# Two-band expert tiles, and bursts of matmuls in the first steps

## The diff under test

The first 25 expert tiles stay as they were. The last 14 become 11 tiles, each of two bands of 64 rows, and each band has an expert of its own: 25 + 22 = 47 picks instead of 39. In such a tile the token band is the stationary operand of the first layer (64 columns of the array for each band) and 512 columns of the weights move; the hidden values come out with tokens on the partitions, DVE adds the bias rows, TensorE turns them back with eight transposes, and ACT applies the relu. ACT also copies the second band's second-layer weights (128 x 2048) into a buffer of their own. Two 1 MB weight loads and two 5 KB bias rows, each spread over 64 partitions, are loaded for a tile. At the start, the 56 matmuls on ones become 44, and 30 and 36 more are issued at the end of the score work of the steps -2 and -1. At step -2 the queries are turned after the scores, and in the steps below 0 the maximum is turned after the queries. GpSimd fills the padding and row numbers at step 0 instead of at once.

```diff
-TILES = TOK // P + E - 1
+FULL = TOK // P - E + 1
+BAND = 64
+BANDS = P // BAND
+MIXED = -(-((TOK - FULL * P) // BAND + E - 1) // BANDS)
+TILES = FULL + MIXED
+PICKS = FULL + BANDS * MIXED
...
+        w1_more = sb("w1_more", [P, KC, F], F32)
+        w1_bands = [[w1_now[1], w1_more], [w1_now[2], w1_now[0]]]
+        w2_now = sb("w2_now", [P, 2, F], F32)
+        t_bias = [sb(f"t_bias{i}", [P, F + D], F32) for i in range(2)]
+        hid_rows = [p_t[:, H // 2 * i:H // 2 * i + H // 2, :].rearrange("p h t -> p (h t)") for i in range(2)]
...
-        WARM_UP = 56
+        WARM_UP = {FIRST: 44, -2: 30, -1: 36}
...
-                    if i >= FULL_TILES:
+                    if i < FULL:
+                        first = sp.value_load(tile_row[0:1, i:i + 1], min_val=0, max_val=SPARE)
+                        sp.dma_start(t_in[i % 4][:, :], routed[bass.ds(first, P), :]).then_inc(t_loaded[i % 4], 16)
+                    else:
                         sp.wait_ge(pads_out, 16 * E)
                         sp.wait_ge(spare_written, 16)
-                    first = sp.value_load(tile_row[0:1, i:i + 1], min_val=0, max_val=SPARE)
-                    sp.dma_start(t_in[i % 4][:, :], routed[bass.ds(first, P), :]).then_inc(t_loaded[i % 4], 16)
+                        for j in range(BANDS):
+                            n = band_pick(i, j)
+                            first = sp.value_load(tile_row[0:1, n:n + 1], min_val=0, max_val=SPARE)
+                            sp.dma_start(t_in[i % 4][band(j), :], routed[bass.ds(first, BAND), :]).then_inc(t_loaded[i % 4], 16)
...
+                if s.has_mixed(-2):
+                    i = s.tile(-2)
+                    m = mixed_at(i)
+                    for j in range(BANDS):
+                        n = band_pick(i, j)
+                        if m == 0:
+                            sp.wait_ge(hid_done, 2 * (i - 2))
+                        elif m == 1:
+                            sp.wait_ge(hid_done, 2 * (i - 2 + j))
+                        else:
+                            sp.wait_ge(rows_done, 2 * (m - 1))
+                        e = sp.value_load(tile_expert[0:1, n:n + 1], min_val=0, max_val=E - 1)
+                        sp.dma_start(w1_bands[m % 2][j][:, :, :].rearrange("p k f -> p (k f)"),
+                                     w1_rows[bass.ds(e, 1)].rearrange("a p f -> (a p) f")).then_inc(w1_bands_in[m % 2], 16)
...
             pool.wait_ge(cst_in, 16)
-            pool.wait_ge(number_set, 5)
-            pool.memset(pad[:, D:D + 1], NOWHERE).then_inc(pad_set, 1)
-            for p in range(4):
-                pool.tensor_scalar(row[p][:, D:D + 1], const("lane"), float((p - 4) * P), None, ALU.add).then_inc(number_set, 1)
 
             def step(s):
+                if s.number == 0:
+                    prepare()
...
+            def relu_mixed(i, half):
+
+                act.wait_ge(rows_turned, 2 * mixed_at(i) + half + 1)
+                act.activation(hid[i % 2][:, 4 * half:4 * half + 4, :], bank_s[:, 4 + 4 * half:8 + 4 * half, :],
+                               ACT.Relu).then_inc(mixed_read, 1)
+
+            def load_bias(i):
+
+                act.wait_ge(picked, 2 * picks_before(i + 1))
+                if mixed_at(i) >= 2:
+                    act.wait_ge(rows_read, 2 * (mixed_at(i) - 1))
+                    act.wait_ge(t_kept, i - 1)
+                for j in range(BANDS):
+                    n = band_pick(i, j)
+                    e = act.value_load(tile_expert[0:1, n:n + 1], min_val=0, max_val=E - 1)
+                    act.dma_start(t_bias[mixed_at(i) % 2][band(j), :], spread(b_rows[bass.ds(e, 1), :], 0, BAND)).then_inc(bias_in[mixed_at(i) % 2], 16)
...
+                if s.has_mixed(0):
+                    i = s.tile(0)
+                    act.wait_ge(y_done, i - 1)
+                    relu_mixed(i, 0)
+                    relu_mixed(i, 1)
+                    n = band_pick(i, 1)
+                    e = act.value_load(tile_expert[0:1, n:n + 1], min_val=0, max_val=E - 1)
+                    if mixed_at(i) >= 1:
+                        act.wait_ge(y_done, i)
+                    act.activation(w2_now[:, :, :], w2_sb[:, bass.ds(2 * e, 2), :], ACT.Copy).then_inc(w2_set, 1)
...
-            for _ in range(WARM_UP):
-                pe.matmul(bank_y[:, 0:P], ones_bf[:, :], ones_bf[:, :], start=True, stop=True)
+            def keep_warm(n):
+
+                for _ in range(n):
+                    pe.matmul(bank_m[:, 0:P], ones_bf[:, :], ones_bf[:, :], start=True, stop=True)
+
+            keep_warm(WARM_UP[FIRST])
...
+            def first_layer_mixed(i, half, bank):
+
+                for k in range(KC):
+                    for j in range(BANDS):
+                        w1 = w1_bands[mixed_at(i) % 2][j][:, k, 512 * half:512 * half + 512]
+                        last = pe.matmul(bank[band(j), :], t_nt[i % 2][:, k, band(j)], w1, start=(k == 0), stop=(k == KC - 1))
+                last.then_inc(rows_done, 1)
+
+            def second_layer_mixed(i, e):
+
+                pe.wait_ge(w2_set, mixed_at(i) + 1)
+                for c in range(FC):
+                    if c % 4 == 0:
+                        pe.wait_ge(mixed_read, 2 * mixed_at(i) + c // 4 + 1)
+                    cols = slice(D * (c % 4), D * (c % 4) + D)
+                    for j in range(BANDS):
+                        if j == 0:
+                            w2 = w2_sb[:, bass.ds(2 * e + c // 4, 1), cols].rearrange("p a d -> p (a d)")
+                        else:
+                            w2 = w2_now[:, c // 4, cols]
+                        last = pe.matmul(bank_y[band(j), 0:D], hid[i % 2][:, c, band(j)], w2, start=(c == 0), stop=(c == FC - 1))
+                last.then_inc(y_done, 1)
+
+            def mixed_step(s):
+
+                before_it = s.tile(1)
+                n = picks_before(before_it)
+                e = pe.value_load(tile_expert[0:1, n:n + 1], min_val=0, max_val=E - 1)
+                if s.has_tile(0):
+                    i = s.tile(0)
+                    m = mixed_at(i)
+                    pe.wait_ge(w1_bands_in[m % 2], 16 * BANDS * (m // 2 + 1))
+                    pe.wait_ge(t_turned_read, i + 1)
+                    if m == 0:
+                        pe.wait_ge(hid_read, FC * i)
+                    else:
+                        pe.wait_ge(rows_read, 2 * m)
+                    first_layer_mixed(i, 0, bank_o)
+                    first_layer_mixed(i, 1, bank_s[:, 0:4, :].rearrange("p c t -> p (c t)"))
+                pe.wait_ge(y_read, 2 * before_it)
+                if before_it < FULL:
+                    second_layer(before_it, 0, e)
+                    second_layer(before_it, 1, e).then_inc(y_done, 1)
+                else:
+                    second_layer_mixed(before_it, e)
+                if s.has_tile(-1):
+                    turn_rows(s)
+                if s.has_tile(0):
+                    if m >= 1:
+                        pe.wait_ge(mixed_read, 2 * m)
+                    for half in range(2):
+                        pe.wait_ge(rows_read, 2 * m + half + 1)
+                        flat = bank_s[:, 4 + 4 * half:8 + 4 * half, :].rearrange("p c t -> p (c t)")
+                        turn(flat, 0, [hid_rows[m % 2][:, P * c:P * c + P] for c in range(4 * half, 4 * half + 4)]).then_inc(rows_turned, 1)
...
+                if s.has_mixed(0) or s.has_mixed(1):
+                    mixed_step(s)
+                    return
...
-                if s.has(-1) and s.banks_of_tiles_free():
+                if s.has(-1) and s.banks_of_tiles_free() and s.number >= 0:
...
+                if s.has(-3) and s.number != -2:
+                    turn_queries(s)
+                if s.has(-1) and s.number < 0:
+                    turn_max(s)
...
+                if s.number == -2:
+                    turn_queries(s)
+                if s.number in WARM_UP:
+                    keep_warm(WARM_UP[s.number])
...
+            def mixed_bias(t):
+
+                m = mixed_at(t)
+                bias = t_bias[m % 2]
+                dve.wait_ge(t_loaded[t % 4], loaded(t))
+                dve.wait_ge(bias_in[m % 2], 16 * BANDS * (m // 2 + 1))
+                dve.wait_ge(y_read, 2 * (t - 1))
+                dve.tensor_tensor(t_res[t % 2][:, :], t_in[t % 4][:, 0:D], bias[:, F:F + D], ALU.add).then_inc(t_kept, 1)
+                for half in range(2):
+                    src = bank_o if half == 0 else bank_s[:, 0:4, :].rearrange("p c t -> p (c t)")
+                    cols = slice(512 * half, 512 * half + 512)
+                    dve.wait_ge(rows_done, 2 * m + half + 1)
+                    if m >= 2:
+                        dve.wait_ge(rows_turned, 2 * m - 2)
+                    dve.tensor_tensor(hid_rows[m % 2][:, cols], src[:, :], bias[:, cols], ALU.add).then_inc(rows_read, 1)
...
+            def pick_band(n):
+
+                at = PICK * n + 1
...
```

(115 more changed lines are left out.)

## What the kernel has to compute

```python
def xattn(x, ctx, w_proj, b_proj):            # heads of 16, keys = values = ctx
    scores = einsum('bthd,bshd->bhts', q * scale, k * scale)
    out = einsum('bhts,bshd->bthd', softmax(scores), v)
    return out @ w_proj.T + b_proj

def ffn(x, Wr, br, W1, b1, W2, b2):           # W1: 8 x 1024 x 256, W2: 8 x 256 x 1024
    expert_idx = argmax(x @ Wr.T + br)
    h = relu(x @ W1[e].T + b1[e])             # of the token's expert e
    return h @ W2[e].T + b2[e]

x = x + xattn(layernorm(x), ctx_1024, w_proj, b_proj)
x = x + ffn(layernorm(x), Wr, br, W1, b1, W2, b2)
```

## Where the time went without the edit

| what | value |
|---|---|
| time, median of 3 runs | 537.37 us (537.31 to 537.39) |
| the profiled execution: its own time, its span | 537.12 us, 535.2 us |
| TensorE matmul busy | 504.7 us (94%) |
| TensorE weight load busy | 446.7 us (83%) |
| DVE, ACT, POOL busy | 289.6, 251.0, 153.8 us |
| moved by DMA | 88.54 MB, mean 165 GB/s |
| mean granted TensorE clock | 0.983 of full speed |

### Profiler output for the unedited kernel

One profiled execution on the slowest core, in us unless ns is written; L12 is line 12 of the kernel. 1 busy time (PEld: TensorE's weight loads), 2 busy tenths in 40 slices (PEclk: granted clock), 3 DMA queues, 4 the chain that ended last, 5 costly groups with the idle time before them and its releaser, 6 DMA issues.

```text
span 535.2 us, 16389 instructions
## 1 busy us (share of the span) xinstructions
PE 504.7 (94%) x5815; PEld 446.7 (83%) x5815; DVE 289.6 (54%) x1385; ACT 251.0 (47%) x577; POOL 153.8 (29%) x277
## 2 busy tenths in 40 slices
PE   6779999996999999999999999999999999999992
PEld 6567877775888888888888888889999999999992
DVE  6567888887755555555555555344443433443110
ACT  4356677664655444444555444443333333333330
POOL 3124545525323333333332222332211101111101
PEclk9599999999999999999999999999999999999998
DMA  8365666858644544444444433455566665545400
GB/s 225 116 188 182 195 190 181 269 166 304 218 127 148 161 137 167 151 150 150 142 148 151 151 132 130 134 157 181 176 209 218 200 197 196 173 147 183 167 0 0
DMA packets 38158, 88.54 MB, mean 165 GB/s; under 512 B 5693, under 2 KB 24768, under 8 KB 32960
## 3 DMA queue, kind: packets, MB, share of 16 engines
q1 hardware_dynamic: 34096, 78.29, 45.4%
q0 software_dynamic: 3408, 8.66, 4.4%
q10 hardware_dynamic: 576, 0.56, 0.3%
HBM read 77.58 MB, written 10.82 MB: 165 GB/s over the span
## 4 chain that ended last, share of the span: by engine, by line
PE 73%; issue 0%; ACT 0%; DVE 0%; POOL 0%; POOLq 0%; DVEq 0%; ACTq 0%
PE second L507 26%; PE hidden L497 18%; PE scores L497 8%; PE scores L489 6%; PE mixed L578 3%; PE weighed L535 3%; PE weighed L481 3%; PE mixed L481 2%; PE mixed L552 2%; PE second L481 1%; PE mixed L545 0%; PE weighed L520 0%; ACT hid L417 0%; POOL out L375 0%; DVE q_t L836 0%
## 5 line engine op out<-in xcount | busy, mean ns | idle before, releaser
L507 PE MATMUL second<-w_sb,hid 128*128 x624 | 149.3, 382 | 1.0 <-issue 1.0
L507 PEld LDWEIGHTS second<-w_sb,hid 128*128 128x128 f32 x624 | 112.5, 190 | 13.2 <-issue 1.1
L417 ACT ACTIVATE hid<-hidden,b_now 128x128 f32<-128x128 f32 x220 | 62.9, 369 | 106.0 <-PE hidden L497 102.6
L497 PE MATMUL hidden<-t_nt,w_now 128*128 128x128 f32 x880 | 107.2, 275 | 0.0
L497 PEld LDWEIGHTS hidden<-t_nt,w_now 128*128 128x128 f32 x880 | 104.3, 192 | 1.1
L375 POOL DMA_INDIRECT out<-t_out,t_id x39 | 39.7, 1017 | 188.0 <-DVE t_id L844 188.0
L436 ACT ACTIVATE p_t<-scores 128x2048 f32<-128x2048 f32 x32 | 60.1, 1878 | 43.1 <-PE scores L489 43.1
L848 DVE TENSOR_REDUCE smax<-scores 128x16 f32<-128x2048 f32 x32 | 73.2, 2287 | 7.4 <-PE scores L489 6.7
L389 POOL TENSOR_TENSOR xr_sb<-xr_sb,b_proj_sb 128x256 f32<-128x256 f32 x32 | 23.3, 727 | 95.1 <-DMA xr_sb<-in_x 95.1
L417 ACT ACTIVATE hid<-scores,b_now 128x128 f32<-128x128 f32 x92 | 26.3, 368 | 48.9 <-PE scores L497 47.6
L489 PE MATMUL scores<-q_t,k_t 32*128 32x128 f32 x1024 | 38.5, 287 | 7.6 <-DVE smax L848 7.6
(11 more groups left out here) (110 smaller groups left out, 675.5 us busy)
## 6 DMA issues: line engine op xcount, KB each, us to landing
w_now<-in_w_rows SPq DMA_DIRECT2D x39, 1024.0 KB, 5.4
k_t<-in_ctx_heads SPq DMA_DIRECT2D x32, 256.0 KB, 3.5
w_sb<-in_w_chunks SPq DMA_DIRECT2D x16, 512.0 KB, 4.6
t_in<-routed SPq DMA_DIRECT2D x39, 136.0 KB, 2.2
v_one<-in_ctx_rows SPq DMA_DIRECT2D x32, 136.0 KB, 3.5
x_sb<-in_x SPq DMA_DIRECT2D x32, 128.0 KB, 2.9
xr_sb<-in_x SPq DMA_DIRECT2D x32, 128.0 KB, 3.4
b_sb<-in_b SPq DMA_DIRECT2D x1, 1024.0 KB, 7.9
```

Source lines behind the costliest of these rows:

```text
L417: act.activation(hid[i % 2][:, n, :], src[:, c, :], ACT.Relu, bias=b1_now[i % 2][:, n:n + 1]).then_inc(hid_read, 1)
L497: last = pe.matmul(bank[:, c, :], w1_now[i % 3][:, k, f:f + P], t_nt[i % 2][:, k, :], start=(k == 0), stop=(k == KC - 1))
L507: last = pe.matmul(bank_y[:, 0:D], hid[i % 2][:, n, :], w2, start=(n == 0), stop=(n == FC - 1))
```

## Measured

Run time went up by 2.2%.

| kernel | median us (lowest to highest) | ratio to before, 95% interval |
|---|---|---|
| before | 537.38 (537.31 to 538.10) | |
| after | 548.59 (546.25 to 549.48) | 1.022 (1.0186 to 1.0255) |

The change made the kernel 11.2 us slower; the forecast was 529.5 us. The profiled execution after took 548.93 us with a span of 547.1 us, against 537.12 and 535.2 before.

What follows compares the result with a forecast made beforehand. TensorE was taken as the bound of the expert stage: 88 + 4.5 + 4.5 = 97 us against 101.5. With the start, 537.4 - 4.5 - 3.4 = 529.5 us, range 523.5 to 536.5.

Steps and rivals of the forecast that it cites:

- The step that failed: Mixed tiles: transfers of 8.2 to 8.95 us against 8.0 us of TensorE, adding 0.5 us for nine tiles, 4.5 us.
- the change of form: Where the tiles change to two bands: TensorE waits for a relu, 1.3 us.
- TensorE's own time: Mixed tiles: some 8.0 us of TensorE each, 88 us for 11, with the halves of the array side by side.
- the two layers: Mixed tiles: each layer keeps its 3.4 to 3.5 us if the array's halves work side by side.
- the turns: Mixed tiles: eight new turns on TensorE, about 0.11 us each without their drain, 0.9 us a tile.
- The waits at the ends: Mixed stage: 1.3 us at the change of form and 3.2 us at the end, 4.5 us in the sum.
- the copy: End of the mixed stage: TensorE waits for relus and the copy of the second weights, 3.2 us.
- The start: From 13 to 30 us: bursts in idle gaps hold the clock, 3 us, and GpSimd's put-off work 0.4, together 3.4 us less.
- The strongest way to the other side: Mixed tiles: halves overlap badly or transfers hold each at 9.5 us; 11 tiles with ends 109 us, whole about 541.5 us.
- slower: Whole kernel: the outcome that the change makes it slower, chance 0.09, against faster 0.86 and within 0.2% 0.05.

## Review

### Why the prediction was wrong

The main cause of the slowdown: a tile of two bands moves 2.97 MB, which keeps the DMA engines busy 0.96 of the time at 298 GB/s and takes 9.98 us a tile, while its products need 8.28 us of TensorE. In the changed kernel the 11 tiles took 120.8 us where the 14 before took 105.1. With the bias rows loaded only once the same 11 took 100.9 us and the kernel 529.5 us, and with the second band's weights left out 99.2 us and 528.1 us, beside 535.2 and 535.95 us for the kernel before on the same chips. With a third pair of weight buffers and the weights loaded first, TensorE had its weights in time, and over six tiles in a row, at a clock of 1.00, a tile still took 10.04 us with the DMA engines busy 0.99 of the time at 295 GB/s.

- The step that failed: the forecast put the transfers at 8.2 to 8.95 us a tile against 8.0 us of TensorE, and took 0.5 us a tile over TensorE's time for nine tiles, 4.5 us in all. The extra 1.7 MB were priced at 382 to 397 GB/s, the best slices of a stretch that was half idle, or at its mean rate while busy, 338 GB/s. Under the full load of two queues the weights' queue moved 341 GB/s and the bias rows 237, which is 2.8 us a tile for the bias rows where 390 GB/s would give 1.7. The DMA engines were busy 0.96 of 9.98 us, 9.6 us a tile. A run with bursts of matmuls on ones ahead of each wait managed a tile in 9.40 us, at 317 GB/s and with almost no waits for weights, and the run with three pairs of buffers took 10.04 us; so the transfers need some 9.4 to 10 us, and what makes the difference between these is open.
- What was not in the sum: the waits as TensorE sees them, and the clock. Against the kernel without the second band's weights, waits for weights and the change of form added 11.4 us over the 11 tiles (12.7 us against 1.3), TensorE's busy time rose by 8.9 us (103.9 against 95.0 us for the same 656 instructions, at a granted clock of 0.93 against 1.00), and two waits for DVE added 1.2. Together that is 21.5 us, the difference of 120.8 and 99.2. This says how TensorE spent the time and not what caused it. By an estimate the period alone, 9.98 us less 8.28 over 11 tiles, makes 18.7 us of it. That the low clock follows the waits is read from the trace, but that it costs anything of its own isn't shown: with three pairs of buffers the tile took as long at a clock of 1.00, and with the bursts one profiled stretch took 8.0 us less while the timed ratio stayed the same (1.021 against 1.022).
- TensorE's own time: forecast 8.0 us a tile, 8.28 measured. The bands do run side by side: the two layers take 3.49 and 3.55 us where 3.4 to 3.5 was forecast, and the turns 0.96 us for the hidden values and 0.28 for the token rows. Over 11 tiles the miss is 3.1 us. Even without any wait for weights the new form gains 5.9 us over the 14 tiles (99.2 against 105.1) and not the 9 us of the forecast.
- The waits at the ends: 1.3 us for the change of form and 3.2 us for the copy were forecast. Without the second band's weights they measured 1.3 and 2.8 us. In the changed kernel the copy took 2.8 us as well, and a wait of 4.4 us for weights stood in the place of the first.
- The start: forecast 3.4 us. The queries of the same step are turned 2.0 us earlier in the changed kernel and 2.4 us earlier in the kernel with the start alone. The bursts held the clock as forecast, 1.00 instead of 0.63, and the idle gap fell from 2.51 to 1.14 us. In the times the start alone is worth 1.9 us by the medians, within the uncertainty (ratio 0.9956 to 1.0016). In the profiled execution of the changed kernel the mixed tiles begin 3.6 us earlier than before. The 1.6 us beyond the start arise in code that both share (between 120 and 180 us TensorE was busy 54.9 us before and 57.6 after). They needn't come from the change: the changed kernel and four variants of it with nearly the same code up to this point reached it between 416.8 and 421.0 us.
- The strongest way to the other side was named with the right mechanism, transfers that hold each mixed tile at 9.5 us, with 541.5 us. It was given too small a chance, as "slower" had 0.09 in all, and it was still 7 us short: 9.98 us a tile makes 5.3 us of that over 11 tiles.

### What to carry to other kernels

A change that removes work from the bounding engine by adding bytes has to be priced at the rate that the queues keep when they are full and mixed (here 293 to 317 GB/s for 2.97 MB a tile), not at the best slices of a half idle stretch. When transfers and products come out as close as here (8.2 to 8.95 us against 8.0), work the sum out a second time with the transfers as the bound before choosing. Compare TensorE's busy time for the same instructions too, not only its idle time: a lower clock shows there and in no wait, and whether it costs anything has to be tested. In this stage, short of bandwidth, weights that were always in time didn't shorten the period (10.04 us against 9.98), and the small loads behind them in the same queue came later.

### What the runs showed of the hardware that was not expected

- 64 partitions that read one 5 KB row and 64 that read rows of their own took the same within the uncertainty: 237 and 235 GB/s.
- Transfers slow each other beyond the sharing of time. By its own busy time the queue of the weights and token rows moved 371 GB/s without the bias loads and 341 with them; the bias rows moved 275 GB/s with half of the weights and 237 with all. The rate was lower where the token rows are a larger part of what the queue carries, with one expert's weights a tile: 329 GB/s in the kernel before, without bias loads, and 320 with them. The slices reach 430 GB/s (with three pairs of buffers), but over the 90 us from 420 to 510 us with both queues full no run went above 317. The Trainium skill, "DMA: Bandwidth & Descriptors", section "Specifications", gives 435 GB/s as the ceiling of the fabric; the slices stay below it, and the full stretch is far from it.
- The lower clock came without a long idle time: after one wait of 2.50 us the products were at half rate from 0.9 us later on, for about 3.5 us (granted clock 0.51 to 0.55). After a wait of 2.27 us in the same stretch the clock stayed at 1.00.
